# A normalisation with gamma and beta moved from GpSimd and ScalarE to VectorE, in the gate stage of a two-layer recurrent network

## The edit

GpSimd no longer forms the shift nor applies gamma and beta, and ScalarE no longer scales. VectorE does the whole affine step at the end of its iteration, in two passes of four instructions each, one per block of 256 features: `(xn - mean) * gamma`, then `(...) * rstd + beta`. GpSimd keeps the inverse deviations, the scaling of the attention outputs and the residual sum.

```diff
--- before.py
+++ after.py
@@ -822,7 +822,7 @@
         hotT = t.sb("g_hotT", [NTILE, S])
         stats, mv = ([t.sb(f"g_{n}{i}", [P, NBLK, c]) for i in range(2)] for n, c in (("stats", 6), ("mv", 2)))
         rstd = [t.sb(f"g_rstd{i}", [P, NBLK]) for i in range(2)]
-        shift, power = t.sb("g_shift", [P, NBLK]), t.sb("g_power", [P, NBLK])
+        power = t.sb("g_power", [P, NBLK])
         cst2 = t.sb("g_cst2", [P, A["consts2"].shape[1]])
         gamma, beta, want = (t.sb("g_" + n, [P, HID]) for n in ("gamma", "beta", "want"))
         slope_sum = t.sb("g_slope_sum", [NTILE, SLICE])
@@ -926,7 +926,6 @@
         def _(pool):
             nc.gpsimd.memset(power[:, :], -0.5).then_inc(preset, 1)
             pool.wait_ge(preset, 1)
-            pool.wait_ge(norm_in, 48)
 
             def scale(b):
                 for kind in (FFN, ATTN):
@@ -937,19 +936,8 @@
             def inv_std(b, n):
                 pool.wait_ge(var_ready, 2 * b + n + 1)
                 nc.gpsimd.tensor_scalar(rstd[n][:, :], mv[n][:, :, 1], EPS, None, ALU.add).then_inc(pool_step, 1)
-                pool.wait_ge(pool_step, 5 * b + n + 1)
+                pool.wait_ge(pool_step, 2 * b + n + 1)
                 nc.gpsimd.tensor_tensor(rstd[n][:, :], rstd[n][:, :], power[:, :], ALU.pow).then_inc(rstd_ready, 1)
-
-            def affine(b):
-                pool.wait_ge(rstd_ready, 2 * b + 2)
-                nc.gpsimd.tensor_tensor(shift[:, :], mv[1][:, :, 0], rstd[1][:, :], ALU.mult).then_inc(pool_step, 1)
-                pool.wait_ge(pool_step, 5 * b + 3)
-                nc.gpsimd.tensor_scalar(shift[:, :], shift[:, :], -1.0, None, ALU.mult).then_inc(pool_step, 1)
-                y = xf[b % PAR]
-                pool.wait_ge(xf_scaled, b + 1)
-                nc.gpsimd.tensor_tensor(y[:, :, :], y[:, :, :], gamma[:, :].unsqueeze(1).broadcast_to([P, NBLK, HID]), ALU.mult).then_inc(pool_step, 1)
-                pool.wait_ge(pool_step, 5 * b + 5)
-                nc.gpsimd.tensor_tensor(y[:, :, :], y[:, :, :], beta[:, :].unsqueeze(1).broadcast_to([P, NBLK, HID]), ALU.add).then_inc(xf_ready, 1)
 
             scale(0)
             for b in range(B + 1):
@@ -965,7 +953,6 @@
                 if b:
                     inv_std(b - 1, 0)
                     inv_std(b - 1, 1)
-                    affine(b - 1)
 
         @block.tensor
         def _(pe):
@@ -1033,15 +1020,6 @@
                     act.wait_ge(xt_out[b % PAR], 16 * (b // PAR))
                 nc.scalar.activation(xT[b % PAR][:, 0, :, :], turned, ACT.Copy).then_inc(hi_ready, 1)
 
-            def scale_again(b):
-                act.wait_ge(pool_step, 5 * b + 4)
-                if b >= PAR:
-                    act.wait_ge(sl_ready, b - 1)
-                for k in range(NBLK):
-                    last = nc.scalar.activation(xf[b % PAR][:, k, :], xn[b % PAR][:, k, :], ACT.Identity,
-                                                bias=shift[:, k:k + 1], scale=rstd[1][:, k:k + 1])
-                last.then_inc(xf_scaled, 1)
-
             def take_lookup(b):
                 act.wait_ge(hot_psum, b + 1)
                 nc.scalar.activation(hotT[:, :], ps[0:NTILE, 6, :], ACT.Copy).then_inc(hot_turned, 1)
@@ -1060,7 +1038,6 @@
                                          ACT.Sigmoid).then_inc(sig_ready, 1)
                 if 1 <= b <= B:
                     take_hi(b - 1)
-                    scale_again(b - 1)
                 if b >= 3:
                     take_lookup(b - 3)
                 if 1 <= b <= B:
@@ -1097,7 +1074,7 @@
                 last.then_inc(stat_ready, 1)
                 dve.wait_ge(stat_ready, 2 * b + n + 1)
                 if n and b:
-                    dve.wait_ge(xf_scaled, b)
+                    dve.wait_ge(xf_ready, b)
                 for k in range(NBLK):
                     last = nc.vector.bn_aggr(mv[n][:, k, :], stats[n][:, k, :])
                 last.then_inc(var_ready, 1)
@@ -1121,6 +1098,21 @@
             def take_lo(b):
                 dve.wait_ge(hi_ready, b + 1)
                 nc.vector.tensor_tensor(xT[b % PAR][:, 1, :, :], turned, xT[b % PAR][:, 0, :, :], ALU.subtract).then_inc(lo_ready, 1)
+
+            def affine(b):
+                q = b % PAR
+                dve.wait_ge(norm_in, 48)
+                if b >= PAR:
+                    dve.wait_ge(sl_ready, b - 1)
+                dve.wait_ge(var_ready, 2 * b + 2)
+                for k in range(NBLK):
+                    last = nc.vector.scalar_tensor_tensor(xf[q][:, k, :], xn[q][:, k, :], mv[1][:, k, 0:1], gamma[:, :], ALU.subtract, ALU.mult)
+                last.then_inc(xf_scaled, 1)
+                dve.wait_ge(xf_scaled, b + 1)
+                dve.wait_ge(rstd_ready, 2 * b + 2)
+                for k in range(NBLK):
+                    last = nc.vector.scalar_tensor_tensor(xf[q][:, k, :], xf[q][:, k, :], rstd[1][:, k:k + 1], beta[:, :], ALU.mult, ALU.add)
+                last.then_inc(xf_ready, 1)
 
             def route(b, between):
                 q = b % PAR
@@ -1166,6 +1158,8 @@
                     take_lo(0)
                 if b >= 2:
                     route(b - 2, lambda: take_lo(b - 1) if b <= B else None)
+                if 1 <= b <= B:
+                    affine(b - 1)
 
             for n, (src, op) in enumerate(((least, ALU.min), (most, ALU.max))):
                 nc.vector.tensor_reduce(ends64[:, n, :], src[:, :].rearrange("p (k t) -> p t k", k=NBLK), AXX, op).then_inc(ends_ready, 1)
```

## The program it belongs to

```python
# layer 0
x = x + s * g
xn = _layernorm(x, axis=-1)
# layer 1's gate, of xn
mu = jnp.mean(x, axis=-1, keepdims=True)
var = jnp.mean(jnp.square(x - mu), axis=-1, keepdims=True)
xn = (x - mu) * jax.lax.rsqrt(var + LN_EPS) * ln_gamma + ln_beta
xf = xn.reshape(N, D)
...
input_sigs = jnp.sign(xf)
cluster_scores = input_sigs @ cluster_sigs.T
best_cluster = jnp.argmax(cluster_scores, axis=-1)
tile_scores = input_sigs @ tile_sigs.T
in_cluster = cluster_assign[None, :] == best_cluster[:, None]
tile_idx = jnp.argmax(jnp.where(in_cluster, tile_scores, -jnp.inf), axis=-1)
tok_dims = DIMS[tile_idx]
x_slice = jnp.take_along_axis(xf, tok_dims, axis=1)
tok_min = x_slice.min(axis=1)
tok_max = x_slice.max(axis=1)
```

## The kernel as it stood

| | |
|---|---|
| time, median of 3 | 3029.89 us (3027.91 to 3032.33) |
| profiled execution: time, span | 3029.7 us, 3027.9 us |
| busy, whole span | PE 2586.3, DVE 1989.8, ACT 1713.1, POOL 808.7 us |
| gate stage, 1022 to 1279 us of the span | PE 111.95, DVE 191.88, ACT 50.74, POOL 129.89 us busy in 257.00 us |
| granted TensorE clock in that stretch | 0.65 of full speed |

### Profiler output for the unedited kernel

How to read it: one execution, slowest core, us unless ns; L and a number is a source line. 1 busy time by engine, 2 the same in 40 slices (tenths; PEclk the granted TensorE clock), 3 DMA queues, 4 the chain that set the end, 5 groups by cost and what they waited for, 6 DMA issues and landing times.

```text
span 3027.9 us, 50790 instructions
## 1 busy us (share of the span) xinstructions
PE 2586.3 (85%) x17764; PEld 1891.7 (62%) x17764; DVE 1989.8 (66%) x6055; ACT 1713.1 (57%) x3749; POOL 808.7 (27%) x891
## 2 busy tenths in 40 slices
PE   4888499999999345299999899999999999999997
PEld 2444133334333234177787788888888888888886
DVE  3232577777776178868888776666666666666664
ACT  2443377777777122166666666665666666656663
POOL 3666265521212365211111111111111111111111
PEclk9999699999999666599999999999999999999999
DMA  2444455643331454221111211011101011010100
GB/s 83 134 152 133 132 178 189 187 134 109 110 108 45 152 188 161 93 103 57 39 57 60 81 47 39 21 38 55 44 22 38 22 36 66 20 39 20 38 12 10
DMA packets 137544, 246.20 MB, mean 81 GB/s; under 512 B 23504, under 2 KB 96720, under 8 KB 132176
## 3 DMA queue, kind: packets, MB, share of 16 engines
q1 hardware_dynamic: 123344, 215.18, 21.9%
q0 software_dynamic: 13952, 27.82, 3.0%
HBM read 158.42 MB, written 84.49 MB: 80 GB/s over the span
## 4 chain that ended last, share of the span: by engine, by line
PE 37%; DVE 10%; ACT 7%; issue 3%; DMA 0%; POOL 0%; SPq 0%; DVEq 0%; POOLq 0%
PE ps L1439 10%; PE ps L1533 7%; PE ps L1516 6%; PE ps L1493 4%; PE ps L1504 4%; DVE m_delta L1762 3%; DVE m_delta L1759 2%; PE ps L1474 2%; PE ps L1523 2%; DVE m_sk L1725 2%; ACT m_eq L1615 1%; ACT m_kT L1612 1%; PE ps L1461 1%; ACT m_at L1638 1%; ACT m_pr L1628 1%
## 5 line engine op out<-in xcount | busy, mean ns | idle before, releaser
L786 DVE CUSTOM_DVE_ANT_0 a_masked<-ps,a_behind 128x128 bf16<-128x128 f32 (+3 forms) x1024 | 446.8, 488 | 139.6 <-PE ps L672 137.9
L1439 PE MATMUL ps<-m_xT,m_wqk 128*128 128x512 f32 x1536 | 422.2, 411 | 13.0 <-DVE m_mask_b L1934 10.8
L758 ACT ACTIVATE a_p<-ps 128x1024 f32<-128x1024 f32 (+2 forms) x384 | 338.2, 882 | 149.7 <-PE ps L697 147.9
L1392 POOL TENSOR_TENSOR m_pr<-m_pr,m_prec 128x512 f32<-128x512 f32 x128 | 133.3, 1041 | 932.9 <-DVE m_prec L1735 932.9
L1646 ACT ACTIVATE m_am<-ps,m_rd 64x128 f32<-64x128 f32 x896 | 263.2, 357 | 122.3 <-DVE m_rd L1755 119.9
L1516 PE MATMUL ps<-m_delta,m_kn 128*128 128x129 f32 x1792 | 265.6, 284 | 54.8 <-DVE m_delta L1762 36.5
L1439 PEld LDWEIGHTS ps<-m_xT,m_wqk 128*128 128x128 f32 x1536 | 271.5, 190 | 60.5 <-DVE m_mask_b L1934 11.0
L672 PE MATMUL ps<-a_k,a_q 96*128 96x128 bf16 (+3 forms) x1024 | 232.7, 309 | 85.8 <-DVE a_rowmax L786 46.8
L1516 PEld LDWEIGHTS ps<-m_delta,m_kn 128*128 128x128 f32 x1792 | 239.0, 191 | 106.7 <-DVE m_delta L1762 71.4
L1770 DVE TENSOR_TENSOR m_mem<-ps,m_mem 128x258 f32<-128x258 f32 x448 | 187.1, 426 | 149.5 <-PE ps L1516 140.9
L1533 PE MATMUL ps<-m_wo,m_at 128*128 128x256 f32 x1024 | 244.3, 392 | 2.1 <-DVE m_at L1778 2.1
(11 more groups left out here) (248 smaller groups left out, 5018.1 us busy)
## 6 DMA issues: line engine op xcount, KB each, us to landing
m_xT<-xt_dram SPq DMA_DIRECT2D x32, 1024.0 KB, 4.8
parts<-p_part SPq DMA_DIRECT2D x192, 128.0 KB
a_q<-parts SPq DMA_DIRECT2D x64, 192.0 KB
a_k<-parts SPq DMA_DIRECT2D x64, 192.0 KB
values<-p_v SPq DMA_DIRECT2D x16, 544.0 KB, 4.7
a_v<-values SPq DMA_DIRECT2D x64, 136.0 KB
outs<-a_o POOLq DMA_DIRECT2D x256, 34.0 KB
a_q<-parts SPq DMA_DIRECT2D x64, 128.0 KB
```

The costliest lines, as they stand in the source:

```text
L758: nc.scalar.activation(pt[u % 2][:, h0:h0 + n, START[k]:START[k + 1]], src, ACT.Exp, scale=float(HD) ** -0.5).then_inc(exp_done, 1)
L786: last = nc.vector.tensor_tensor_reduce(masked[:, to:to + wide], ps[:, 4 + at % 2, h * wide:(h + 1) * wide], behind[:, S - wide:S], 1.0, - ...
L1439: last = nc.tensor.matmul(ps[:, bank, :], weights, x, start=(c == 0 and n == 0), stop=(c == KC - 1 and n == 2))
```

## Expected

The prediction took VectorE to set the pace of the gate stage, whose gains or losses go straight to the end. Its terms, -25 + 20 + 10 + 1 - 1 + 4 = +9 us, gave 3038 us, range 3030 to 3045.

## On the chip

About level: a run takes 0.43% more time than it did.

The changed kernel took 3042.12 us (median of six, 3038.62 to 3045.18) against 3028.89 us for the kernel before beside it: a ratio of 1.0043, interval 1.003 to 1.0055, so 13 us slower. The execution that was profiled took 3045.18 us, the slowest of the six (span 3043.4).

The account below looks back on a forecast made before the run.

Parts of the forecast that it names:

- GpSimd's passes cost VectorE 3.6 us in each of seven blocks: Gate stage, VectorE's comparison and product under GpSimd's gamma and beta passes: removing these passes saves 25 us.
- The two passes cost 2.85 us per block: VectorE's added affine work, two passes of four 256-wide instructions, about 1.4 us each: 20 us for seven blocks.
- The sign ahead of the sigmoid makes VectorE's gate wait 2.04 us in five more blocks, and the last routing 1.1 us: ScalarE takes the affine result's sign before the next sigmoid, so VectorE waits: 10.2 us, plus about 1.1 us.
- GpSimd's two scalings of the attention outputs start earlier and hold up two instructions, 1 us more in each of four blocks: Scalings start some 8 us earlier, behind the inverse deviation, under two VectorE instructions instead of one: 4 us more.
- The first block gives 1 to 3 us back: First block of the gate stage: a gain of 1 to 3 us, entered in the sum as -1.
- the forecast's way to a kernel that is not slower: GpSimd's scalings meet instructions they do not hold up, removing 4 us and about 8 us of earlier holding up: 3026 us.

## Looking back

### Why the prediction was right, and which of its terms were off

The change made the kernel 13 us slower because it gave VectorE, which sets the pace of the gate stage, as much work as it freed it from, and a new wait on top: ScalarE now takes the sign of the affine result, which VectorE finishes last, ahead of the sigmoid that VectorE's next gate needs. Per steady block VectorE got 3.6 us back and spends 3.42 us on the two passes; the new wait of 2.04 us per block is what shows at the end. With the sign alone moved behind the next sigmoid, and everything else as changed, the kernel took 3028.50 us, which can't be told from the kernel before (ratio 0.9992, 0.9983 to 1.0002).

Point by point, with 3038 us forecast and 3042 measured:

- *GpSimd's passes cost VectorE 3.6 us in each of seven blocks.* Held. The two VectorE instructions under them, a comparison and a product, fell from 1.99 and 3.25 us to 0.43 and 1.23, together 3.58 us. With two GpSimd passes of the same size put back on a tile that nobody reads, the kernel took 3069.55 us, 27 us more: what GpSimd holds up goes to the end. The Trainium skill, in "SBUF — State Buffer", section "Who interferes with whom", says that a VectorE instruction with two SBUF inputs contends with a GpSimd instruction that reads SBUF. It calls the port pair that the two engines share "an exclusive lock". The trace agrees: a 32-wide instruction on two SBUF tiles took 1.83 us under GpSimd and 0.19 us without, while the 1024-wide one that takes an operand from PSUM kept its 1.22 us. Two tiles to read are not the only case, though: a `tensor_scalar` that reads one SBUF tile was held up as well (2.32 us against 0.29).
- *The two passes cost 2.85 us per block.* Too small: the term mis-sized most. They take 3.42 us, 23.9 instead of 20 us for seven blocks. The prediction put a pass between 1.22 us (one instruction of 1024 elements) and 1.7 us (four of 256) and chose 1.4; a pass takes 1.71 us from start to start, the upper end, as one of its four instructions lasts 0.48 us. With one of the passes left out the kernel took 3028.87 us, 13 us less than with both, where eight passes of 1.71 us make 13.7, so the price is paid about in full.
- *The sign ahead of the sigmoid makes VectorE's gate wait 2.04 us in five more blocks, and the last routing 1.1 us.* Held: the gate's idle time was 2.04 us (2.03 once), and 1.12 us stood ahead of the last routing. The 2.04 us had been read from the first block of the kernel before, where the same chain ran already. Moving the sign took 12.6 us out of the stage, six waits of 2.04 us (these five and that of the first block) and a little more; the wait ahead of the last routing stayed.
- *GpSimd's two scalings of the attention outputs start earlier and hold up two instructions, 1 us more in each of four blocks.* The mechanism held, the size was 2.7 and not 4 us: before, one instruction lost 2.03 us (2.32 against 0.29); after, two lost 1.64 and 0.73 us in three blocks, and 1.63 and 2.13 us in the one where a transfer landed late and the second scaling started later. So the forecast's way to a kernel that is not slower, scalings that meet nothing they hold up, did not come about.
- *The first block gives 1 to 3 us back.* It did not: from the second gate to the third it took 34.03 us against 33.71. The scalings of a later block ran under the first affine pass and stretched it from 1.67 to 4.93 us; in the kernel before they began only as the affine step ended. Without these 3.26 us the block would have given 2.9 us back, an estimate from the two figures. The prediction saw that the scalings would move, but not that they would meet this pass.

By measured terms the sum is -25.1 + 23.9 + 10.2 + 1.1 + 2.7 + 0.3 = 13.1 us (GpSimd's passes, VectorE's passes, the five waits, the last wait, the scalings, the first block), where 9 us had been forecast; the passes make nearly all of the difference, as the scalings and the first block cancel. The stage grew by 11.8 us between the second gate and its last copy. Part of what is missing is the gap ahead of the normalisation, 2.20 instead of 2.31 us in each of six blocks; the rest was not traced. The Trainium skill, in "Perfetto Trace Analysis", section "Optimizing Scalar/DVE Operations", warns that moving work between GpSimd and VectorE might not help because they share a read port. Here that exchange alone was about even: 3028.50 us with the sign moved, where a wait of 2.04 us that the kernel before has was gone too. The loss came from the order on ScalarE.

The profiled execution of the changed kernel needed 41.2 us from its first instructions on the sums to the second gate, where the other four profiles needed 35.0 to 35.7, because the first transfers came more slowly: GpSimd's first scalings, which wait for them, began 6.7 us apart and not 5.2. The comparison by stage begins behind that stretch.

### What to carry to other kernels

When an engine's instructions are longer than the same shapes elsewhere in the trace, the excess is a price that moving the other engine's work really removes; but set against it the new work at the measured length of the very instruction, or at the upper end of what its nearest rows allow, and look at what each consumer's program order puts behind the moved result. A result that becomes an engine's last of an iteration should not be consumed, in another engine's order, ahead of what the first engine needs to begin the next one. Moving one instruction in ScalarE's order was worth about 13 us here, as much as a whole pass on VectorE.

### What the runs showed of the hardware

The affine instruction, with a scalar per partition, takes longer than a `scalar_tensor_tensor` of the same width with a constant (L1130 and L1132, 0.42 us). Whether the scalar is the reason was not tested apart. One line of the changed kernel, with its least, median and longest duration in ns:

```profile
L1114 DVE SCALAR_TENSOR_TENSOR g_xf<-g_xf,g_rstd,g_beta x32: 478/480/486, 1074.2 to 1275.8; 128x256 f32<-128x256 f32 x32
```

Four in a row take 1.67 us, against 1.38 us for four `tensor_scalar` of 256 elements with two such scalars, which have only one tensor operand.

What a GpSimd instruction costs the VectorE instruction that meets it followed from how long the GpSimd instruction (2.34 us) still had to run, and not from the width of the VectorE instruction. In the changed kernel one of 32 elements lost 1.64 us where it began 0.56 us behind GpSimd's, and another 0.73 us where it began later. With GpSimd's two passes put back one of 256 lost 2.08 us (2.50 against 0.42), beginning 0.12 us behind. In that kernel two such VectorE instructions stood in a row and GpSimd had two instructions in a row too: one VectorE instruction got through between them, and the next was held up again. It goes the other way as well: GpSimd's addition on 4 elements, 0.23 us elsewhere, took 1.11 us beside VectorE's 1024-wide product of two SBUF tiles (L1123).
